# Causal attention: the values of two groups of keys multiplied in one visit

### Which function is being tuned?

```python
def _causal_attn(q, k, v):
    d_k = q.shape[-1]
    s = jnp.einsum('bhqd,bhkd->bhqk', q, k) / math.sqrt(d_k)
    L, S = (q.shape[-2], k.shape[-2])
    mask = jnp.tril(jnp.ones((L, S), dtype=bool))
    s = jnp.where(mask, s, -jnp.inf)
    a = jax.nn.softmax(s, axis=-1)
    return jnp.einsum('bhqk,bhkd->bhqd', a, v)
...
y = _causal_attn(q, k, v)
e = v[:, :, 1:, :] - y[:, :, :-1, :]
k2 = (x[:, :-1] @ W_k2 + b_k2).reshape(B, T - 1, H, d).transpose(0, 2, 1, 3)
q2 = q[:, :, 1:, :]
y2 = _causal_attn(q2, k2, e)
```

### Which lines change?

The visit of group n moves to 4(n//2*2+2)+3.4, so that the visits of an even group and the odd one behind it stand at the same place, and eight heads are multiplied one after the other. The odd groups' visits stay where they were, the even groups' come four tiles of scores later. The exponentials get a fourth buffer, and what waits for a buffer counts with four. GpSimd's masks follow the same list.

```diff
--- before.py
+++ after.py
@@ -1159,11 +1159,12 @@
 
 
     LEAD = 13
+    EB = 4
     STEPS = 2 * QUADS
     timed = [(i, "E", i) for i in range(NE)]
     timed += [(-NE - LEAD + NE * (s + 0.5) / NS, "S", s) for s in range(NS)]
     timed += [(-LEAD + 0.3, "M", 0), (-LEAD + 5.2, "T", 0)]
-    timed += [(QH * (n + 1) + 3.4, "V", n) for n in range(NG)]
+    timed += [(QH * (n // 2 * 2 + 2) + 3.4, "V", n) for n in range(NG)]
     for qc, n in enumerate((TPC - 1, NG - 1)):
         timed += [(QH * (n + 1) + 4.9, "C", qc), (QH * (n + 1) + 9.1, "Y", qc)]
     SCHEDULE = [(what, n, -int(at // NE)) for at, what, n in sorted(timed, key=lambda x: x[0] % NE)]
@@ -1178,7 +1179,7 @@
         max_all = S.sb("max_all", [P, P], BF16)
         max_parts = max_all[:, 0:NM * QH * TPB].rearrange("p (a i j t) -> p a i j t", a=NM, i=2, j=2)
         max_rows = S.sb("max_rows", [NM * QH * TPB, P], BF16)
-        e = S.sb("e", [P, 3, QH, CH])
+        e = S.sb("e", [P, EB, QH, CH])
         y = S.sb("y", [P, 2, CH])
         recip = S.sb("recip", [P, 2, TPC, QH])
         p_s = [S.ps(f"p_s{n}", [P, 2, CH]) for n in range(2)]
@@ -1233,7 +1234,7 @@
             def _(pool):
                 def mask(m, n):
                     strict = int(m >= QUADS)
-                    kt, buf = GROUPS[n][1], (m * NG + n) % 3
+                    kt, buf = GROUPS[n][1], (m * NG + n) % EB
                     wait(pool, e_done, m * NE + (n + 1) * QH)
                     ins = pool.affine_select(out=e[:, buf, :, 0:P], in_=e[:, buf, :, 0:P], compare_op=ALU.is_ge, fill=0.0,
                                              base=-strict, pattern=[[0, QH], [1, P]], channel_multiplier=-1)
@@ -1314,7 +1315,7 @@
                         wait(pe, e_masked, diagonals(m, n))
                     for j in range(QH):
                         mm = pe.matmul(p_y[32 * j:32 * j + VW, q0 - qc * CH:q0 - qc * CH + w],
-                                       V[m // QUADS][:, unit + j, kt, :], e[:, (m * NG + n) % 3, j, 0:w],
+                                       V[m // QUADS][:, unit + j, kt, :], e[:, (m * NG + n) % EB, j, 0:w],
                                        start=(kt == 0), stop=(kt == qc * TPC + TPC - 1), skip_group_check=True,
                                        tile_position=(0, 32 * j))
                     mm.then_inc(pv_done, 1)
@@ -1347,8 +1348,8 @@
                     at = m * NE + i
                     wait(act, e_scores, at + 1)
                     if j == 0:
-                        wait(act, pv_done, m * NG + n - 2)
-                    act.activation(e[:, (m * NG + n) % 3, j % 2 * 2 + j // 2, 0:w], p_e[at % 3][:, 0:w], ACT.Exp).then_inc(e_done, 1)
+                        wait(act, pv_done, m * NG + n - (EB - 1))
+                    act.activation(e[:, (m * NG + n) % EB, j % 2 * 2 + j // 2, 0:w], p_e[at % 3][:, 0:w], ACT.Exp).then_inc(e_done, 1)
 
                 def copy_result(m, qc):
                     wait(act, pv_done, m * NG + (TPC, NG)[qc])
```

### What did one profiled run look like?

One profiled execution on the slowest core, in us unless ns is written; L12 is line 12 of the kernel. 1 busy time (PEld: TensorE's weight loads), 2 busy tenths in 40 slices (PEclk: granted clock), 3 DMA queues, 4 the chain that ended last, 5 costly groups with the idle time before them and its releaser, 6 DMA issues. The chain is left out here.

```text
span 2969.9 us, 41091 instructions
## 1 busy us (share of the span) xinstructions
PE 2196.1 (74%) x12932; PEld 1296.0 (44%) x12932; DVE 1910.8 (64%) x4371; ACT 1440.1 (48%) x3073; POOL 489.8 (16%) x636
## 2 busy tenths in 40 slices
PE   1683473688899846538999997999999646783867
PEld 1352351233333234415555553555555334662656
DVE  2673436777788424647777774777777577476737
ACT  2304322277677622436656663656566435353524
POOL 1001232011211132531111111111111240003000
PEclk9896686699999858669999998999999757996999
DMA  3002012110101011000000000000000000300030
GB/s 70 8 0 92 14 57 82 33 34 23 34 23 34 1 37 42 0 14 4 7 4 6 4 3 15 3 7 4 6 4 3 1 8 0 93 0 1 1 93 15
DMA packets 80849, 64.99 MB, mean 22 GB/s; under 512 B 20671, under 2 KB 72127, under 8 KB 80415
## 3 DMA queue, kind: packets, MB, share of 16 engines
q1 hardware_dynamic: 78174, 57.70, 7.2%
q0 software_dynamic: 2496, 5.13, 0.5%
HBM read 47.55 MB, written 13.93 MB: 21 GB/s over the span
## 5 line engine op out<-in xcount | busy, mean ns | idle before, releaser
L1777 ACT ACTIVATE mix_h_weights<-mix_h_weights,mix_h_neg_max 128x1024 f32<-128x1024 f32 x256 | 294.2, 1149 | 351.4 <-DVE mix_h_neg_max L1839 351.3
L1351 ACT ACTIVATE mix_a_e<-mix_a_p_e 128x512 f32<-128x512 f32 (+3 forms) x768 | 329.3, 499 | 183.5 <-PE mix_a_p_e L1302 179.8
L1834 DVE CUSTOM_DVE_ANT_0 mix_h_weights<-mix_h_p_s,mix_h_bias 128x512 f32<-128x512 f32 x512 | 343.5, 672 | 0.4
L1379 DVE TENSOR_REDUCE mix_a_part_max<-mix_a_p_s 128x2 f32<-128x1024 f32 (+1 forms) x256 | 286.5, 1154 | 57.6 <-PE mix_a_p_s L1284 36.3
L1716 PE MATMUL mix_h_p_t<-ident,mix_h_weights 128*128 128x128 f32 x2048 | 269.1, 274 | 46.3 <-ACT mix_h_turned L1785 43.5
L1716 PEld LDWEIGHTS mix_h_p_t<-ident,mix_h_weights 128*128 128x128 f32 x2048 | 228.6, 141 | 118.2 <-ACT mix_h_weights L1777 61.9
L1728 PE MATMUL mix_h_p_y<-mix_h_turned,mix_h_vals 128*64 128x512 f32 x1024 | 275.0, 617 | 0.0
L1706 PE MATMUL mix_h_p_s<-mix_h_k,mix_h_q 128*128 128x512 f32 x512 | 247.2, 483 | 7.9 <-DVE mix_h_k L1822 6.8
L1302 PE MATMUL mix_a_p_e<-mix_a_q,mix_a_k 50*128 50x512 bf16 (+3 forms) x768 | 204.5, 340 | 30.3 <-DMA mix_a_q<-mix_a_max_rows 14.8
L1707 PE MATMUL mix_h_p_s<-mix_h_k,mix_h_q 128*128 128x512 f32 x512 | 203.9, 398 | 0.0
L1278 PE MATMUL mix_a_p_s<-mix_a_k,mix_a_q 48*128 48x512 bf16 (+3 forms) x768 | 159.8, 350 | 57.8 <-DMA mix_a_k<-mix_k 41.8
(11 more groups left out here) (680 smaller groups left out, 4422.8 us busy)
## 6 DMA issues: line engine op xcount, KB each, us to landing
ffn_raw<-in_L_ffn_W_dram SPq DMA_DIRECT2D x8, 512.0 KB, 7.4
mix_k<-mix_proj_split_parts SPq DMA_DIRECT2D x12, 256.0 KB, 3.3
mix_a_q<-mix_q SPq DMA_DIRECT2D x32, 96.0 KB
mix_a_k<-mix_k SPq DMA_DIRECT2D x32, 96.0 KB
moe_b<-in_L_ffn_b_dram SPq DMA_DIRECT2D x1, 2048.0 KB, 10.7
mix_a_q<-mix_q SPq DMA_DIRECT2D x32, 64.0 KB
mix_a_k<-mix_k SPq DMA_DIRECT2D x32, 64.0 KB
mix_h_wo<-in_L_attn_Wo_dram SPq DMA_DIRECT2D x64, 32.0 KB, 2.1
```

Of the source, the lines that this page charges most:

```text
L1351: act.activation(e[:, (m * NG + n) % 3, j % 2 * 2 + j // 2, 0:w], p_e[at % 3][:, 0:w], ACT.Exp).then_inc(e_done, 1)
L1379: ins = dve.tensor_reduce(part_max[:, :, pair, at], slot[:, :, 0:w], AX, ALU.max, negate=True)
L1777: act.activation(weights[t % 2][:, :], weights[t % 2][:, :], ACT.Exp, bias=neg_max[:, t:t + 1], accum_out=sums[k][:, t:t + 1]).then_inc(x_ ...
L1834: dve.tensor_tensor_reduce(weights[t % 2][:, c * CH:(c + 1) * CH], p_s[c][:, :], bias[k % 2][:, at:at + CH], 1.0, -3.0e38, ALU.add, ALU.ma ...
```

### How long did it take before?

| | before |
|---|---|
| median of three runs | 2968.73 us |
| profiled execution: its own time, its span | 2971.59 us, 2969.9 us |
| the attention stage's exponentials, first to last | 564.6 to 1034.4 us |
| exponentials (L1351), 768 | 329.3 us busy, mean 499 ns, 183.5 us idle before them |
| scores for them (L1302), 768 | 204.5 us busy |
| products with the values (L1316), 1536 | 167.8 us busy, 14.9 us idle before them |
| maxima (L1379), 256 | 286.5 us busy |

### What was expected?

TensorE's order of work was taken to set the attention step; of a gross saving of 19 to 48 us from 96 fewer visits, about half of the middle, some 15 us, survives, giving 2954 us, between 2936 and 2973.

### Did it help?

The kernel now needs 1.2% more time.

The changed kernel takes 3005.42 us (median of 4 runs, 3002.16 to 3009.86) against 2970.66 us for the kernel before beside it: a ratio of 1.0117, 95% interval 1.0098 to 1.0135. It is slower by 35 us. The profiled execution took 3003.46 us.

The account below looks back on a forecast made before the run.

Parts of the forecast that it names:

- TensorE's share of the work sets the step, and less of it shortens the stage: Attention stage: TensorE, busy 87.91 of 100 us and nearest its limit, sets a step's length; shortening its share shortens the stage.
- Each visit that falls away saves 0.20 us, or 0.50 with the switch from scores to values: 19 to 48 us: Visits to the values, attention stage: 96 fall away, each saving a fixed 0.20 us (19 us); at most 48 with the switch.
- the 1.88 forecast: Merged visit to the values: two full groups take about 2 x 1.04 - 0.20 = 1.88 us.
- the price of the switch: TensorE going from scores to values: the array drains, 0.30 us from the last scores' matmul to the first weight load.
- About half of the saving survives: Attention stage: about half of the middle of the gross saving, some 15 us, was expected to survive.
- The fourth buffer keeps ScalarE's room: Buffers of exponentials: a fourth keeps the room ScalarE has now, so no new wait of that kind arises.
- The way to slower: ScalarE behind a merged visit: idles 1.54 us per pair instead of 1.40, adding 13 us, giving 2982 us; chance of slower 0.18.

### Why was the prediction wrong?

The forecast was 2954 us, faster by some 15 us; the kernel is slower by 35 us (3005.42 us for 2970.66; ratio 1.0117, 1.0098 to 1.0135).

**The main cause.** A visit to the values that handles two groups at once makes TensorE alternate between a lull, in which it waits for the others, and a stretch of up to 1.90 us in which it serves nobody. ScalarE has at most three tiles of scores in stock, VectorE two slots for the maxima. At the full clock this makes a step 1.1 us longer, in both attentions (29.43 to 30.53 us in step 1, 28.51 to 29.58 in step 11), some 17 us over 16 steps. The rest goes mostly with TensorE's granted clock, which was at its lower level more often. That the merging is the cause is shown: with the fourth buffer alone and every visit where it was, the kernel took 2965.84 us, 1.0001 of the time before; with single visits, all as late as the merged ones or later, a step of the second attention took 28.27 us on average against 28.24, and 27.98 against 27.74 where the DMA's wait was shortest, so that lateness makes up at most 0.25 of the 1.1 us. (That kernel as a whole took 2979.33 us, since in the first attention the late result held up GpSimd's errors and masks.) That it works through the few buffers is read from the timeline; no run gave ScalarE or VectorE more of them.

**Two mechanisms, one at each clock.** The first is the step at the full clock. In step 11 VectorE idles 0.95 us behind the first merged visit, then works 5.75 us without a break, TensorE waits 0.36 and 0.53 us for its slots, and ScalarE 0.92 us for TensorE. With VectorE's maximum taken over half of its columns in both kernels, the loss in such a step was 0.6 us instead of 1.1, so about half of it goes through VectorE's two slots.

The second is the clock. In the profiled execution it was at half, 1.2 GHz, for 57.1 us of the stage instead of 40.1; at most half of the 17 us more, 8.5 us, is lost directly. Together with the 17 us at the full clock this is about 26 of the 27 us that the stage grew by. The timed runs give an estimate for the whole program: the time at half clock is twice the share that the mean clock lacks of the full one, so a mean granted clock of 0.868 for 0.871 is about 27 us more of it, at most 14 us lost. The clock alone can do as much as the whole change: with only groups 4 and 5 merged the kernel took 3001.41 us (1.0109) at a mean clock of 0.861, by the same estimate up to 34 us lost. In 14 of its 16 steps that visit met the half clock, and of two steps with the same work ahead of it, one fell to half and took 31.51 us, the other stayed and took 28.21, near the 28.01 of before. With 128 further matmuls in that lull the loss was 14 us over the kernel before with the same 128 matmuls, instead of 31. The Trainium skill, "TensorE: Matmul & The Clock Gate", section "A second HAM failure mode: psum-queue depth-cycling", says that frequent short pauses between groups of matmuls can make the clock swing between its two levels. The trace agrees in part: ahead of that visit the clock fell behind pauses of 0.59 us and less, but behind the same pauses it once stayed up.

**Step by step.**

- *TensorE's share of the work sets the step, and less of it shortens the stage.* This failed first. TensorE is busy 25.64 us in a full-clock step after and 25.75 before, and the step is 1.07 us longer. In this loop of three engines with few buffers what set the step was the order in which TensorE serves the other two, not the sum of its work.
- *Each visit that falls away saves 0.20 us, or 0.50 with the switch from scores to values: 19 to 48 us.* The term was too large. A merged visit was busy for 1.90 us, nearly the 1.88 forecast, but from the start of a visit to the next scores it took 0.97 us for one group and 1.83 for two, so a pair saves 0.11 us, 96 x 0.11 = 11 us in all; the next scores had already overlapped a visit's end. Nor are the 0.30 us from the last scores' matmul to the visit the price of the switch: in the same trace one score matmul begins 0.23 us after another (878.03 to 878.26) and a visit 0.31 us after it (878.57). The Trainium skill, "TensorEngine Tiling (Array Packing)", section "Key Properties", says that a change of tiling mode drains the array. No run here prices that drain by itself: the 0.42 us without weight loads ahead of a visit are in their row a wait for ScalarE, which merging doesn't remove.
- *About half of the saving survives.* This had no row behind it. More than all of it was given back.
- *The fourth buffer keeps ScalarE's room.* Right: alone it changed nothing, and no wait of ScalarE for a buffer of exponentials appeared.
- *The way to slower: ScalarE idles 0.14 us more per pair, 2982 us.* This was the right mechanism at the full clock, and 17 us over 96 pairs are 0.18 us each. It was held for the less likely case, and it left out VectorE, which falls behind in the same visit, and the clock.
- *Not thought of: moving a visit also takes it away from somewhere.* The visit of group 4 had stood between the wide score tiles for which TensorE waits on ScalarE. In 3.50 us at that place TensorE was busy 3.13 us before and 2.63 with the visit moved. In half of the steps the merged visit then met the lower clock and took up to 3.48 us instead of 1.90.

What stays open: why the clock falls in one step and not in the next. With VectorE's maximum halved in both kernels the loss at the full clock was smaller, and still the changed kernel stayed 34.3 us above its base, because the clock was at half for 83.3 us of the stage instead of 32.7; TensorE's pauses don't explain that, since in sum they were shorter than without the edit (57.6 us for 70.7).

### What carries over to other kernels?

When one engine feeds others in turn, compare the length of its longest uninterrupted job with the work that the others hold in their buffers, before counting what a merged job saves; here 1.9 us of one job stood against three tiles of 0.5 to 0.6 us. A job that is moved also leaves a hole where it was: look at what the feeding engine does there; here its clock often fell in the hole, just before the longer job. To tell the two apart, compare steps of the same trace by their granted clock, and the same step before and after, with an eye on waits that vary by themselves, such as the DMA's here.

### What did the runs show of the hardware that was not expected?

- Two stretches of one program with the same TensorE work (2.63 us busy of 3.50) were followed once by the half clock and once by the full one.
- Work that does nothing but fill a pause can pay: 128 repeated matmuls cost the kernel before 0.27%, and cut the loss of the kernel with one merged pair from 31 us to 14.
- A merged visit took 1.90 us at the full clock and 3.60 us at half, and ScalarE's wait behind it grew from 1.56 to 3.43 us, by somewhat more than the visit itself.
